# A selective scan on one core: Softplus combined in PSUM on VectorE, its preparation shortened by a slot, and b_diag laid out in runs of 1 KB

## The edit

Softplus: max(z, 0) + v is still formed by VectorE in dtt. ScalarE then writes w = v + 1 over z in PSUM (`w_of`), VectorE forms dtt = (w - 1) - dtt (`less_v`), ScalarE takes ln(w) in place in PSUM (`ln_of`), and VectorE forms dt = ln(w) - dtt (`dt_of`). The two passes of GpSimd (`minus_err`, `dt_of`), one pass of ScalarE and the tile w_z are gone; a fifth states buffer takes their place.

B: b_parts and b_diag have their axes reordered, and the scratch of B is laid out so that each partition of b_diag reads one run of 1 KB; one DMA stores B in place of four. TensorE reads b_diag with a stride in return.

Order: the steps behind Softplus move to earlier slots (B's store and loads from slot 6 to 5, the transposes of u from 7 to 6, the last part of u from 9 to 8, the first loads of u_stack from 9 to 8), and the stores of u's parts are issued by ScalarE in place of SyncE. The diff leaves out the renamings of the index of the states buffer, the removed semaphore, the memsets' axis names and the temporaries of the ternary weights.

```diff
@@ -46,6 +46,7 @@
...
 LAG = 3
+STATES = 5
@@ -121,22 +122,21 @@
...
         e_z = sb("e_z", [P, H, LC])
-        w_z = sb("w_z", [P, H, LC])
         dtt = [sb(f"dtt{k}", [P, H, LC]) for k in range(2)]
...
         u_parts = [sb(f"u_parts{q}", [P, QT, PARTS, D], BF16) for q in range(2)]
-        b_parts = sb("b_parts", [P, LT, PAIRS, N], BF16)
+        b_parts = sb("b_parts", [P, PAIRS, LT, N], BF16)
         u_stack = [sb(f"u_stack{k}", [P, NBL, D], BF16) for k in range(2)]
-        b_diag = [sb(f"b_diag{k}", [P, NBL, BL, N], BF16) for k in range(2)]
+        b_diag = [sb(f"b_diag{k}", [P, BL, NBL, N], BF16) for k in range(2)]
         c_all = sb("c_all", [P, NG, NLS, G, LS])
         decay = [sb(f"decay{g}", [P, NLS, G, LS]) for g in range(STREAMS)]
-        states = [sb(f"states{k}", [P, G, LS]) for k in range(4)]
+        states = [sb(f"states{k}", [P, G, LS]) for k in range(STATES)]
         past = sb("past", [P, 2, G])
...
         xs = [sb(f"xs{k}", [P, LT, D]) for k in range(2)]
-        xnt = w_z[:, 1].rearrange("p (h l) -> p h l", h=H)
+        xnt = e_z[:, 1].rearrange("p (h l) -> p h l", h=H)
         stats = sb("stats", [P, LT, 6])
...
@@ -193,25 +193,17 @@
             def b_save(c):
                 sp.wait_ge(S["b3_ok"], c + 1)
-                dst = b_scr[c].rearrange("l (t k) m -> t l k m", t=LT)
-                for t in range(LT):
-                    sp.dma_start(dst[t], b_parts[:, t].rearrange("p c n -> p (c n)")).then_inc(S["b_out"], 16)
+                sp.dma_start(b_scr[c].rearrange("c l (k m) -> (l k) c m", k=LS // BL),
+                             b_parts[:].rearrange("p c t n -> p c (t n)")).then_inc(S["b_out"], 16)
             def b_load(c, between=None):
-                sp.wait_ge(S["b_out"], 16 * LT * (c + 1))
-                src = b_scr[c].rearrange("l k (c n) -> l c k n", c=PAIRS)
+                sp.wait_ge(S["b_out"], 16 * (c + 1))
                 for l in range(BL):
...
                         between()
-                    sp.dma_start(b_diag[c % 2][l:P:BL, :, l, :], src[l]).then_inc(S["b_in"], 16)
-
-            def u_save(c, q):
-                sp.wait_ge(u3_ok[q], c + 1)
-                t0 = c * LT + q * QT
-                sp.dma_start(u_scr[t0:t0 + QT].rearrange("t c p d -> p (t c) d"),
-                             u_parts[q][:].rearrange("p t c d -> p (t c) d")).then_inc(u_out[q], 16)
+                    sp.dma_start(b_diag[c % 2][l:P:BL, l].rearrange("p k n -> p (k n)"), b_scr[c, :, l, :]).then_inc(S["b_in"], 16)
             def u_load(c, q):
@@ -237,16 +229,14 @@
...
                     c_load(i, 1, 2, "prod_ok", unit(prev, UPC + 1) + 1 if exists(prev) else None)
-                if s == 6 and exists(nxt):
+                if s == 5 and exists(nxt):
                     b_save(nxt)
...
                     c_load(nxt, 0, 0, "prod_ok", unit(i, 5) + 1)
-                if s == 9 and exists(nxt):
-                    u_save(nxt, 0)
-                    u_save(nxt, 1)
+                if s == 8 and exists(nxt):
                     u_load(nxt, 0)
@@ -286,8 +276,6 @@
...
             b_load(0)
-            u_save(0, 0)
-            u_save(0, 1)
             u_load(0, 0)
...
@@ -309,21 +297,6 @@
...
                                     pattern=[[-1, P]], channel_multiplier=1).then_inc(S["const_ok"], 1)
-
-            def minus_err(c, h):
-
-                n = 2 * c + h
-                pool.wait_ge(S["v_ok"], n + 1)
-                pool.wait_ge(S["t_ok"], n + 1)
-                d = dtt[c % 2][:, h, :]
-                nc.gpsimd.tensor_tensor(d, d, e_z[:, h, :], ALU.subtract).then_inc(S["q_ok"], 1)
-
-            def dt_of(c, h):
-                n = 2 * c + h
-                pool.wait_ge(S["ln_ok"], n + 1)
-                pool.wait_ge(S["q_ok"], n + 1)
-                d = dtt[c % 2][:, h, :]
-                nc.gpsimd.tensor_tensor(d, d, w_z[:, h, :], ALU.add).then_inc(S["dt_ok"], 1)
             def u_of(c, h):
@@ -342,12 +315,8 @@
...
             def prep(c, k):
-                if k in (1, 4):
-                    minus_err(c, k // 4)
-                if k in (2, 5):
-                    dt_of(c, k // 5)
-                if k in (3, 6):
-                    u_of(c, k // 6)
+                if k in (3, 5):
+                    u_of(c, (k - 3) // 2)
                 if k == 7:
...
@@ -428,24 +397,21 @@
...
                 if c:
-                    act.wait_ge(S["q_ok"], n - 1)
+                    act.wait_ge(S["w_ok"], n - 1)
+                if h and c >= 3:
+                    act.wait_ge(S["ffn_ps"], 2 * (c - 3) + 2)
                 nc.scalar.activation(e_z[:, h, :], misc[h][:], ACT.Abs).then_inc(S["abs_z"], 1)
...
                 nc.scalar.activation(e_z[:, h, :], e_z[:, h, :], ACT.Exp, scale=-1.0).then_inc(S["exp_z"], 1)
-                if c:
-                    act.wait_ge(S["dt_ok"], n - 1)
-                if h and c >= 3:
-                    act.wait_ge(S["ffn_ps"], 2 * (c - 3) + 2)
-                act.wait_ge(S["exp_z"], n + 1)
-                nc.scalar.activation(w_z[:, h, :], e_z[:, h, :], ACT.Identity, bias=1.0).then_inc(S["w_ok"], 1)
-
-            def log_z(c, h):
-
-                n = 2 * c + h
-                act.wait_ge(S["w_ok"], n + 1)
-                act.wait_ge(S["t_ok"], n + 1)
-                nc.scalar.activation(e_z[:, h, :], w_z[:, h, :], ACT.Identity, bias=-1.0).then_inc(S["v_ok"], 1)
-                nc.scalar.activation(w_z[:, h, :], w_z[:, h, :], ACT.Ln).then_inc(S["ln_ok"], 1)
+
+            def w_of(c, h):
+
+                act.wait_ge(S["t_ok"], 2 * c + h + 1)
+                nc.scalar.activation(misc[h][:], e_z[:, h, :], ACT.Identity, bias=1.0).then_inc(S["w_ok"], 1)
+
+            def ln_of(c, h):
+                act.wait_ge(S["q_ok"], 2 * c + h + 1)
+                nc.scalar.activation(misc[h][:], misc[h][:], ACT.Ln).then_inc(S["ln_ok"], 1)
             def u_part(c, q, j, ready, count, done):
@@ -458,13 +424,19 @@
...
...
+            def u_save(c, q):
+                act.wait_ge(u3_ok[q], c + 1)
+                t0 = c * LT + q * QT
+                act.dma_start(u_scr[t0:t0 + QT].rearrange("t c p d -> p (t c) d"),
+                              u_parts[q][:].rearrange("p t c d -> p (t c) d")).then_inc(u_out[q], 16)
+
             def b_part(c, j, ready, count, done):
...
                 if j == 0 and c:
-                    act.wait_ge(S["b_out"], 16 * LT * c)
+                    act.wait_ge(S["b_out"], 16 * c)
                 pairs = len(UPART[j::PARTS])
-                nc.scalar.activation(b_parts[:, :, j::PARTS, :],
-                                     bt[:, :, B_AT:B_AT + N].unsqueeze(2).to_broadcast([P, LT, pairs, N]),
+                nc.scalar.activation(b_parts[:, j::PARTS, :, :],
+                                     bt[:, :, B_AT:B_AT + N].unsqueeze(1).to_broadcast([P, pairs, LT, N]),
                                      ACT.Copy).then_inc(S[done], 1)
             def prep(c, k):
@@ -477,30 +449,34 @@
...
                     exp_z(c, 0)
-                if k == 1:
-                    log_z(c, 0)
+                if k in (1, 3):
+                    w_of(c, k // 3)
+                if k in (2, 4):
+                    ln_of(c, k // 4)
                 if k == 2:
                     exp_z(c, 1)
-                if k == 3:
+                if k == 4:
                     b_part(c, 0, "b_ps", c + 1, "b1_ok")
-                    log_z(c, 1)
+                if k == 5:
+                    b_part(c, 2, "brest_ps", 2 * c + 2, "b3_ok")
+                if k == 7:
+                    for q in range(2):
+                        u_part(c, q, 0, S["ut_ps"], 2 * c + q + 1, u1_ok[q])
+                if k == 8:
+                    act.wait_ge(S["aarg_ok"], c + 1)
+                    nc.scalar.activation(a_first[c % 2][:], a_first[c % 2][:], ACT.Exp).then_inc(S["afirst_ok"], 1)
+
+            def prep_end(c, k):
                 if k == 4:
                     b_part(c, 1, "brest_ps", 2 * c + 1, "b2_ok")
-                if k == 5:
-                    b_part(c, 2, "brest_ps", 2 * c + 2, "b3_ok")
+                if k == 7:
+                    for q in range(2):
+                        u_part(c, q, 1, S["urest_ps"], 4 * c + q + 1, u2_ok[q])
                 if k == 8:
                     for q in range(2):
-                        u_part(c, q, 0, S["ut_ps"], 2 * c + q + 1, u1_ok[q])
-                    act.wait_ge(S["aarg_ok"], c + 1)
-                    nc.scalar.activation(a_first[c % 2][:], a_first[c % 2][:], ACT.Exp).then_inc(S["afirst_ok"], 1)
-
-            def prep_end(c, k):
-                if k == 8:
+                        u_part(c, q, 2, S["urest_ps"], 4 * c + q + 3, u3_ok[q])
                     for q in range(2):
-                        u_part(c, q, 1, S["urest_ps"], 4 * c + q + 1, u2_ok[q])
-                if k == 9:
-                    for q in range(2):
-                        u_part(c, q, 2, S["urest_ps"], 4 * c + q + 3, u3_ok[q])
+                        u_save(c, q)
```

(105 more changed lines are left out.)

## The program it belongs to

```python
proj = x @ x_proj_w.T + x_proj_b
dt_r, Bm, C = jnp.split(proj, [64, 80], axis=-1)
dt = softplus(dt_r @ dt_proj_w.T + dt_proj_b)
A = -jnp.exp(A_log)
dA = jnp.exp(einsum('bld,dn->bldn', dt, A))
dBX = (dt * x)[..., None] * Bm[:, :, None, :]
# h[l] = dA[l] * h[l-1] + dBX[l], over l
y = einsum('bldn,bln->bld', h, C)
x = layernorm(x + y)
x = layernorm(x + x @ ternary(weight).T * alpha + bias)
```

## Baseline

| | before |
|---|---|
| time, median of 3 runs | 941.34 us (940.79 to 942.59) |
| profiled execution: its own time, its span | 938.4 us, 936.6 us |
| PE (TensorE matmul) busy | 725.6 us, 77% |
| DVE (VectorE) busy | 730.1 us, 78% |
| ACT (ScalarE) busy | 594.3 us, 63% |
| POOL (GpSimd) busy | 805.9 us, 86% |
| DMA rate over the span | 155 GB/s |
| granted TensorE clock, mean | 0.931 |
| DMA packets, of them under 512 B | 157,059, 85,986 |

### Profiler output for the unedited kernel

The page is one execution under the profiler, slowest core; times in us unless marked ns, Lnnn a source line. Parts: engine busy times, 40 slices in busy tenths (PEclk is TensorE's granted clock), DMA queues, the critical chain, the costliest instruction groups (busy, mean ns, idle before and its releaser), DMA issues. The chain is left out here.

```text
span 936.6 us, 19707 instructions
## 1 busy us (share of the span) xinstructions
PE 725.6 (77%) x7170; PEld 604.2 (65%) x7170; DVE 730.1 (78%) x886; ACT 594.3 (63%) x1141; POOL 805.9 (86%) x808
## 2 busy tenths in 40 slices
PE   3357689697887969788696978879696977969685
PEld 1156577576766757676676767667575866757663
DVE  5048788888787878878787787878889887879982
ACT  4555666667675666767566676756667776665623
POOL 1159898999989899998989999898999999899881
PEclk8559999998999989999998999989999999999997
DMA  2595939495684929377492947749294875829301
GB/s 65 116 204 117 241 88 196 111 206 155 130 251 108 258 46 244 121 169 210 102 255 65 218 137 165 216 105 254 59 224 135 199 183 124 232 65 233 133 1 45
DMA packets 157059, 144.86 MB, mean 155 GB/s; under 512 B 85986, under 2 KB 128292, under 8 KB 156964
## 3 DMA queue, kind: packets, MB, share of 16 engines
q1 hardware_dynamic: 156964, 143.62, 62.3%
HBM read 119.98 MB, written 23.59 MB: 153 GB/s over the span
## 5 line engine op out<-in xcount | busy, mean ns | idle before, releaser
L596 DVE TENSOR_TENSOR_SCAN states<-decay,dbx 128x1024 f32<-128x1024 f32 x256 | 583.8, 2283 | 83.8 <-PE dbx L739 32.3
L404 POOL TENSOR_TENSOR states<-states,c_all 128x1024 f32<-128x1024 f32 x256 | 604.0, 2360 | 21.5 <-DVE states L596 1.6
L739 PE MATMUL dbx<-b_diag,u_stack 128*128 128x64 bf16 x4096 | 292.5, 255 | 109.8 <-DVE states L596 86.1
L739 PEld LDWEIGHTS dbx<-b_diag,u_stack 128*128 128x128 bf16 x4096 | 258.4, 127 | 165.2 <-DVE states L596 105.7
L422 ACT ACTIVATE decay<-dtt,a_neg 128x508 f32<-128x508 f32 x512 | 333.8, 706 | 0.0
L754 PE MATMUL y<-ident,states 128*128 128x128 f32 x2048 | 288.9, 287 | 9.1 <-DVE xs L618 9.0
L754 PEld LDWEIGHTS y<-ident,states 128*128 128x128 f32 x2048 | 242.1, 151 | 10.8 <-issue 10.1
L518 ACT ACTIVATE xs<-xs,shift,rstd 128x256 f32<-128x256 f32 x128 | 69.6, 591 | 49.0 <-POOL shift L362 48.9
L583 DVE TENSOR_TENSOR dbx<-dbx,past 128x8 f32<-128x8 f32 x240 | 39.1, 163 | 67.0 <-POOL past L376 33.5
L458 ACT ACTIVATE u_parts<-misc 128x512 bf16<-128x512 f32 x96 | 51.7, 584 | 52.5 <-PE misc L817 52.4
L376 POOL TENSOR_TENSOR past<-a_first,states 128x8 f32<-128x8 f32 x192 | 41.3, 215 | 42.2 <-DVE states L596 41.9
(11 more groups left out here) (62 smaller groups left out, 496.1 us busy)
## 6 DMA issues: line engine op xcount, KB each, us to landing
c_all<-c_scr SPq DMA_DIRECT2D x128, 512.0 KB, 8.3
u_stack<-u_scr SPq DMA_DIRECT2D x256, 128.0 KB, 7.2
u_scr<-u_parts SPq DMA_DIRECT2D x32, 384.0 KB, 3.7
xt<-in_x_t SPq DMA_DIRECT2D x16, 512.0 KB, 13.5
xs<-in_x SPq DMA_DIRECT2D x16, 512.0 KB, 12.6
out_y<-xs SPq DMA_DIRECT2D x16, 512.0 KB, 7.0
b_diag<-b_scr SPq DMA_DIRECT2D x256, 8.0 KB
b_scr<-b_parts SPq DMA_DIRECT2D x64, 32.0 KB, 1.9
```

The costliest lines, as they stand in the source:

```text
L404: nc.gpsimd.tensor_tensor(hs[:], hs[:], c_all[:, g // H, ls], ALU.mult).then_inc(S["prod_ok"], 1)
L596: nc.vector.tensor_tensor_scan(out=states[n % 4][:].rearrange("p g l -> p (g l)"), data0=decay[g][:, ls].rearrange("p g l -> p (g l)"), da ...
L739: last = nc.tensor.matmul(dbx[n % 2][:, b, :, k::LS // BL].rearrange("p g l -> p l g"), u_stack[c % 2][:, blk, h * P:(h + 1) * P], b_diag[ ...
```

## Expected

GpSimd was taken to set the steady pace before, VectorE after the change. 941 us less 25 (27 over the whole kernel, 2 taken off for waits on ScalarE) and less 4 at the start gave 912 us, between 890 and 935.

## Timing with the edit

New time over old: 0.9288, so faster.

| | before | after |
|---|---|---|
| time, median | 941.97 us (940.79 to 946.94) | 872.91 us (871.83 to 876.03) |
| ratio | | 0.9288 (95%: 0.9248 to 0.9328) |
| span of the profiled execution | 936.6 us | 870.4 us |
| VectorE busy in the span | 730.1 us, 78% | 759.8 us, 87% |
| GpSimd busy | 805.9 us, 86% | 727.0 us, 84% |

The kernel is 69 us faster, where 29 were forecast. The time went out of VectorE's idle time. By the whole spans VectorE worked 29.7 us more and idled 95.9 us less, 110.6 in place of 206.5 us (span less busy time).

What follows compares the result with a forecast made beforehand.

Steps and rivals of the forecast that it cites:

- the wait for `past`: Steady part, VectorE behind GpSimd's products: 31.7 us of idling, which should mostly vanish with GpSimd relieved.
- the states' transposes: Steady part: 28.0 us of VectorE's idling, laid to GpSimd's products, should mostly vanish, more so with a fifth states buffer.
- the wait for `dbx` that was to stay: Steady part: VectorE's 23.7 us of waiting for PE's `dbx` counted among about 66 us of idling that stay.
- the wait for the exponential: Steady part: VectorE's 19.0 us of waiting for the exponential counted among about 66 us of idling that stay.
- VectorE's new work: Steady part: two more VectorE operations per half, 685 ns each; 52 of them add 36 us, making 648 us.
- The sum: Steady part: 648 us of VectorE work and about 66 us of idling make 714 us in place of 737.
- the start: Before the first scan: u's store on ScalarE's queue lets u_stack loads follow b_diag's at once, 3 to 5 us sooner.
- the layout of b_diag: Loads of b_diag: runs of 1 KB relieve the transfers but gain little time of themselves.
- The way to a slower kernel: VectorE's new operations wait for ScalarE ahead of scans, 1 us for each of 64: about 960 us; chance of slower 0.11.

## Afterwards

### Why the prediction was too small

**The main cause.** The kernel became 69 us faster because VectorE, which carries the scans, idled 95.9 us less and had only 29.7 us more to do. In the steady stretch of 218 scans, 737 us long before, its idle time fell from 125 to 44 us. Two causes behind GpSimd make up most of that: the wait for `past`, 31.7 us, and one hole in front of the ninth of a chunk's 16 scans, 34.4 us, which came by way of TensorE standing for GpSimd's u. The forecast had the first and a third of the second.

- **Right: GpSimd's load held VectorE directly.** The forecast said that VectorE's wait for `past`, which GpSimd forms between its products, would vanish once GpSimd lost two passes per half. It did, from 33.5 to 0.5 us over the whole kernel. With idle passes of 62.5 us put back on GpSimd (four states buffers) the kernel took 899.5 us against 876.3 without, 23 us more, and the wait for `past` was 18.0 us again.

- **Right in size, not in its reason: the states' transposes.** The forecast put this wait, 28.0 us of the stretch, down to GpSimd's products too, and it went. But 12.7 us of it stood in front of the ninth scan and went with that hole. Another 10.3 us stood in front of the thirteenth: with GpSimd relieved and four states buffers 9.5 us of them were still there, and the load put back on GpSimd didn't lengthen the wait. The fifth buffer took these away, and 10.2 us of waits for ScalarE's decays came in their place (for the decays 4.0 us of the stretch before, 11.2 after).

- **Wrong, the step that failed: the wait for `dbx` that was to stay.** The forecast let VectorE's 23.7 us for `dbx` stand among 66 us of remaining idle time, as if TensorE were not held by GpSimd. 21.7 us of them stood in front of the ninth scan, and all of these vanished. TensorE works in order, and the transposes of u stood in its order ahead of the next `dbx`; u came from GpSimd as the last of three passes per half. Over the whole kernel TensorE waited 28.6 us for u before and 0.7 after, and 27.1 us for ScalarE's parts of u, now 6.7. In the trace it then formed `dbx` at a granted clock of 0.50, in 1.91 us where 1.06 is usual, and this too was in VectorE's wait. That the hole comes from the chain leaving GpSimd, and not from the earlier slots, is shown three times: with only the two combinations moved off GpSimd and the slots as before, TensorE's wait for u was 2.9 us and 3.0 us were left in front of the ninth scan; with the full change and u's last steps, or all steps behind Softplus, in later slots, nothing was left there, though TensorE still waited 16.6 and 19.9 us for the parts of u. Passes on GpSimd for which nobody waits didn't bring it back either (2.4 us for u).

- **Right, though the trace hides it: the wait for the exponential.** The forecast let its 19.0 us stand; it reads 2.0 us after. But 14.7 us for `dbx` now stand in the same place, in front of the sixteenth scan, as the addition has come ahead of VectorE's first Softplus step. With that step put back into its old place it was 19.0 us for the exponential again, and the time the same within its interval (874.8 us).

- **Mis-sized: VectorE's new work.** The forecast took 52 operations of 685 ns as 36 us. They last 677 ns in the mean, but VectorE's busy time over the same number of scans grew by 21 us. The timeline of the kernel after, with the addition of `past`, the new operation and the scan, and in the second fence an addition followed at once by its scan in the run with w in SBUF:

```profile
401.53 0.16 DVE L559 TENSOR_TENSOR dbx<-dbx,past 128x8 f32<-128x8 f32 x1
401.60 0.68 DVE L590 SCALAR_TENSOR_TENSOR dtt<-misc,dtt 128x512 f32<-128x512 f32 x1
402.19 2.28 DVE L572 TENSOR_TENSOR_SCAN states<-decay,dbx 128x1024 f32<-128x1024 f32 x1
```

```profile
402.69 0.16 DVE L560 TENSOR_TENSOR dbx<-dbx,past 128x8 f32<-128x8 f32 x1
402.94 2.29 DVE L573 TENSOR_TENSOR_SCAN states<-decay,dbx 128x1024 f32<-128x1024 f32 x1
```

  From the addition to the scan it is 0.66 us with the operation and 0.25 without, so it costs 0.41 us of time here: records that follow each other overlap, and the operation fills the gap between the addition and the scan. So it is in 25 places; in 28 others the new operation stands beside another one, and there the stretch is 0.60 us longer (0.985 against 0.388 us, 1.268 against 0.671). In busy time, counted from the end of the record before, a new operation adds 0.59 us, 28 us for the 48 in 212 scans of the stretch. The other 7 us of the difference lie in the old records: those of the scans and additions overlap more with their neighbours now that VectorE idles less.

- **The sum.** For the steady stretch the forecast was 648 us of work and 66 of idling, 714; measured were 633 and 44, 677. So 15 of the missing 37 us are VectorE's busy time and 22 the idle time, about as much as the wait for `dbx` in front of the ninth scan (21.7 us); the smaller changes, for the decays upward and elsewhere downward, nearly cancel.

- **Not seen: what the gain hangs on.** The forecast priced VectorE's new operations from one that reads PSUM, and gave no word to why. The same two operations with all operands in SBUF took 1.5 to 1.7 us in the mean in place of 0.68, and the kernel (four buffers) 938.3 us in place of 876.3. Moved alone, with SBUF operands, they made the kernel before slower (967.5 us). In the trace such an operation, started within GpSimd's product, ends 0.55 us after the product does; started ahead of it, it takes 0.67 us and the product 0.35 us more than its 2.36. By the Trainium skill, "SBUF — State Buffer", section "Who interferes with whom", a VectorE instruction with two SBUF inputs contends with a GpSimd instruction that reads SBUF, while one with at most one SBUF input, outside the 2-port modes, doesn't; the traces here agree with both halves (1717 and 1518 ns against 684 and 682 in the run that differs in nothing else).

- **Not seen: the slots must keep step.** The forecast gave the earlier slots no value. With u's last steps one slot later, where they were before, the kernel took 895.9 us, 23 more, and TensorE waited 29.5 us for u_stack against 15.7; with B's steps and the second half's u later too, 926.8 us. Before, at 54 us per chunk, u_stack came just in time (0.7 us of waiting in the steady stretch); at a pace of 50 us per chunk the same slots are too late (14.2 us). The transfers don't get shorter with the slots: from the first issue to the last landing of a chunk's u_stack it is about 21 us before, 23 after and 21 with the later slots.

- **Nearly right: the start, and the layout of b_diag.** The store of u on ScalarE's queue was to bring 3 to 5 us. It took away the 3.0 us between the loads of b_diag and those of u_stack, but the loads of b_diag began 1.95 us later, and the first scan started 1.9 us earlier. That the runs of 1 KB gain little was not refuted and not shown: with the old layout the kernel took 881.6 us, 9 us more, and its interval (0.9315 to 0.9421) touches that of the full change (0.9248 to 0.9328).

- **The way to a slower kernel** did not come: the forecast feared 1 us of waiting for each of the 64 new operations, and took 2 us off for it in its sum; they waited 4.0 us in all. That way was also priced too low: 941 + 64 + 44 us less the 81 us saved on GpSimd are 968 us and not about 960.

The parts don't add up. Taking one out costs 23 us (u's slots), 54 (all later slots) or 62 (operands in SBUF), more in sum than the whole gain of 69: each of them lets a different limit, close behind the first, take over. No run made the rest of the change without the move off GpSimd, so what the slots, the queue and the fifth buffer would give alone stays open.

### What to carry to other kernels

When work leaves the engine that sets the pace, look also for the engines that wait for its results in order, and count the waits that they cause further on as going with it. Sort the waits by their place in the loop: one hole can bear another name after the change, and one name can cover two holes. Ask of an operation that moves to VectorE beside a busy GpSimd where its operands lie: with one of them in PSUM it ran at 0.68 us, with all in SBUF at over twice that. And a faster pace needs an earlier preparation, as transfers keep their length while the slots shrink.

### What the runs showed of the hardware

- VectorE and GpSimd held each other up when VectorE read two SBUF operands: 2.56 us for an operation of 0.67 us, and in the other order 2.71 us for a product of 2.36. With one operand in PSUM, 33 operations that started inside a product took 0.68 us.
- An independent VectorE operation of 0.68 us, set between a small operation and the scan that needs its result, cost 0.41 us; beside another VectorE operation it cost 0.60 us.
- After TensorE had stood for 2.46 and 1.94 us of the nine before, 16 matmuls of `dbx` took 1.91 us at a granted clock of 0.50 (1.2 GHz); at 1.00 (2.4 GHz) they took 1.07.
- A load of b_diag cost SyncE nearly the same to issue in either layout, 0.57 us in the median with 256 runs of 32 B and 0.54 with 8 of 1 KB.
- With 58,000 fewer packets under 512 B (27,874, not 85,986) the DMA engines moved the steady part's bytes at 180 GB/s with a busy share of 0.68; before it was 167 GB/s at 0.67.
